# Edge tiles over blocks of 256 nodes with an fp32 node table, in a three-layer graph network on one core

**Profiler page.** The page is one execution under the profiler, slowest core; times in us unless marked ns, Lnnn a source line. Parts: engine busy times, 40 slices in busy tenths (PEclk is TensorE's granted clock), DMA queues, the critical chain, the costliest instruction groups (busy, mean ns, idle before and its releaser), DMA issues. The chain is left out here.

```text
span 9678.2 us, 154872 instructions
## 1 busy us (share of the span) xinstructions
PE 6564.2 (68%) x36760; PEld 4489.8 (46%) x36761; DVE 4040.8 (42%) x8101; ACT 3510.5 (36%) x6893; POOL 7067.7 (73%) x7340
## 2 busy tenths in 40 slices
PE   5777777776677777767756767777768555555555
PEld 5555555444444444444444544444443333333333
DVE  4444444444455444445444333333326333333334
ACT  2222222222222222222222222222225777777776
POOL 3777777776777777777777777777774777777775
PEclk8888888888788888888878888888889777777777
DMA  4555555655455555565535555556557222222222
GB/s 128 157 156 158 156 158 157 157 159 142 114 154 152 153 154 153 151 153 154 160 112 145 167 157 163 164 156 158 158 151 266 54 54 54 54 54 54 54 54 67
DMA packets 916181, 1288.14 MB, mean 133 GB/s; under 512 B 189739, under 2 KB 614198, under 8 KB 915302
## 3 DMA queue, kind: packets, MB, share of 16 engines
q1 hardware_dynamic: 665470, 803.11, 26.4%
q0 software_dynamic: 234672, 481.46, 22.0%
q10 hardware_dynamic: 15840, 0.91, 0.1%
HBM read 853.06 MB, written 433.45 MB: 133 GB/s over the span
## 5 line engine op out<-in xcount | busy, mean ns | idle before, releaser
L827 POOL DMA_INDIRECT agg<-tab_b,agg x5280 | 5090.4, 964 | 1644.2 <-issue 1593.6
L960 PE MATMUL ps<-ident,agg 128*128 128x128 f32 x5280 | 1682.0, 319 | 1890.9 <-DMA agg<-tab_b,agg 1817.9
L1588 DVE TENSOR_TENSOR_SCAN agg<-agg,ps 128x512 f32<-128x512 bf16 x1320 | 1685.2, 1277 | 2611.3 <-PE ps L969 2610.0
L962 PE MATMUL ps<-agg,tab_a 128*128 128x128 bf16 x15840 | 2187.4, 246 | 5.6 <-issue 4.9
L1276 ACT ACTIVATE agg<-ps 128x512 f32<-128x512 f32 x1320 | 788.1, 597 | 3506.3 <-PE ps L962 3482.5
L883 POOL DMA_INDIRECT work<-z_tab,work x1708 | 1611.9, 944 | 576.7 <-issue 499.5
L969 PE MATMUL ps<-agg,w 128*128 128x512 f32 x2640 | 1887.4, 805 | 3.3
L1152 PE MATMUL ps<-tab_a,work 128*128 128x256 f32 x3416 | 1227.7, 522 | 917.0 <-DMA work<-z_tab,work 637.6
L960 PEld LDWEIGHTS ps<-ident,agg 128*128 128x128 f32 x5280 | 846.2, 160 | 2099.0 <-issue 1329.9
L962 PEld LDWEIGHTS ps<-agg,tab_a 128*128 x15840 | 1622.3, 109 | 296.4 <-issue 10.8
L1152 PEld LDWEIGHTS ps<-tab_a,work 128*128 128x128 f32 x3416 | 841.3, 258 | 1303.5 <-DVE tab_a L2030 1109.9
(11 more groups left out here) (248 smaller groups left out, 2597.7 us busy)
## 6 DMA issues: line engine op xcount, KB each, us to landing
agg<-row_two SPq DMA_DIRECT2D x1320, 256.0 KB
scan_rows<-agg SPq DMA_DIRECT2D x1320, 256.0 KB
agg<-tab_b,agg POOLq DMA_INDIRECT x5280
z_tab<-tab_a SPq DMA_DIRECT2D x84, 512.0 KB, 3.9
work<-z_tab,work POOLq DMA_INDIRECT x1708, 2.5
tab_b<-work SPq DMA_DIRECT2D x42, 448.0 KB, 3.0
work<-in_x SPq DMA_DIRECT2D x26, 448.0 KB, 5.1
z_tab<-work SPq DMA_DIRECT2D x14, 512.0 KB, 3.8
```

The source lines that it names most:

```text
L827: g.indirect_dma_start(rows[k][:, t, :], None, tab_b, bass.IndirectOffsetOnAxis(ap=idx[at.h][:, at.j * GT + t:at.j * GT + t + 1], axis=0)) ...
L960: mm(to, rows[at.k][:, t, :], ident[:, :], is_transpose=True, start=True, stop=False)
L962: last = mm(to, tab_a[:, bass.ds(blk[t] * (3 * P) + h * P, P)], hot_t[at.s][:, t * P:(t + 1) * P], start=False, stop=(h == 2))
L1588: v.tensor_tensor_scan(scan[at.s], cuts[at.k], ps[:, 2 + at.s, :], scan[1 - at.s][:, GT * P - 1:GT * P], ALU.min, ALU.max).then_inc(s_scan, 1)
```

**Timings so far.**

| | before |
|---|---|
| median time | 9684.64 us (9679.1 to 9688.71, 3 runs) |
| span of the profiled execution | 9678.2 us |
| GpSimd (POOL) busy | 7067.7 us, 73% |
| TensorE (PE) busy | 6564.2 us, 68% |
| DVE busy | 4040.8 us, 42% |
| ACT busy | 3510.5 us, 36% |

**Reference program.**

```python
def _edge_conv(x, src, dst, W1, b1, W2, b2, n_nodes):
    m = jnp.concatenate([x[dst], x[src] - x[dst]], axis=-1)
    h = jax.nn.relu(m @ W1 + b1) @ W2 + b2
    agg = jax.ops.segment_max(h, dst, num_segments=n_nodes)
    return jnp.where(jnp.isfinite(agg), agg, 0.0)
# three of these, relu between them; x = layernorm(x + result)
# then: msg = x[dst] / deg[row]; agg = segment_sum(msg, src + n * rel)
#       x = layernorm(x + relu(einsum('rij,rnj->ni', w_rel, agg)))
```

**Modification.** Tiles end at blocks of 256 nodes, so there are 1712 tiles (428 groups a layer; the last four groups run outside the loop). A is one fp32 table instead of three bf16 parts, and the passes that split it are gone. For every tile ACT loads the block number into a register and copies the block (128x256) into one of two fixed buffers. The one-hot matrix is fp32 and has two halves, one for each 128 nodes, and TensorE adds A by two fp32 products at fixed addresses. In layer 0 the last edge rows are found for two halves.

```diff
-    NT = -(-((E + NB * (P - 1)) // P) // (GT * LG)) * GT * LG
+    NT = -(-((E + NS * (P - 1)) // P) // HT) * HT
...
 # TensorE, one group
-                    _, blk = nc.values_load_multi_w_load_instructions(
-                        blocks[0:1, bass.ds(at.g * GT, GT)], engines=[PE_ENGINE], min_val=0, max_val=NB,
-                        skip_runtime_bounds_check_because=WHY)
                     pe.wait_ge(s_hot, at.G + 1)
+                    pe.wait_ge(s_tabs, at.G + 1)
...
-                        for h in range(3):
-                            last = mm(to, tab_a[:, bass.ds(blk[t] * (3 * P) + h * P, P)],
-                                      hot_t[at.s][:, t * P:(t + 1) * P], start=False, stop=(h == 2))
+                        for h in range(2):
+                            last = mm(to, tabs[at.s][:, t, h * P:(h + 1) * P],
+                                      hot_t[at.s][:, h, t * P:(t + 1) * P], start=False, stop=(h == 1))
...
-                        last = mm(ps[:, 6 + at.h, at.j * GT + t:at.j * GT + t + 1], ends[at.s][:, t, :], lane1[:, :],
+                        col = at.j * GT + t
+                        last = mm(ps[:, 6 + at.h, 2 * col:2 * col + 2], ends[at.s][:, t, :], lanes[at.h][:, col, :],
...
 # ACT
+            def copy_tables(l, g, s):
+                _, blk = nc.values_load_multi_w_load_instructions(
+                    blocks[0:1, bass.ds(g * GT, GT)], engines=[ACT_ENGINE], min_val=0, max_val=NS,
+                    skip_runtime_bounds_check_because=WHY)
+                for t in range(GT):
+                    last = a_(tabs[s][:, t, :], table[:, bass.ds(blk[t] * W2P, W2P)], ACT.Copy)
+                last.then_inc(s_tabs, 1)
...
                     a_(h1[at.s], ps[:, at.s, :], ACT.Relu).then_inc(s_h1, 1)
+                    if tables:
+                        copy_tables(l, at.g + 2, at.s)
...
 # DVE
-                    v.tensor_scalar(hot_t[at.s], locs[at.k], pidx[:, 0:1], None, ALU.is_equal).then_inc(s_hot, 1)
+                    v.tensor_scalar(hot_t[at.s][:, 0, :], locs[at.k], pidx[:, 0:1], None, ALU.is_equal)
+                    v.tensor_scalar(hot_t[at.s][:, 1, :], locs[at.k], pidx_up[:, 0:1], None, ALU.is_equal
+                                    ).then_inc(s_hot, 1)
...
 # the table stage: the splitting passes of ACT (high_part, mid_part) and DVE (remainder, low_part) go
-                v.tensor_tensor(blocked(afull[s]), blocked(flat[:, 0:CB * P]),
+                v.tensor_tensor(blocked(chunk_of(table, 2 * i + s)), blocked(flat[:, 0:CB * P]),
                                 b1row[:, l:l + 1, :].to_broadcast([P, CB, P]), ALU.add).then_inc(s_af, 1)
```

More of the change, by code:

```diff
@@ L29 @@
 AX_X = mybir.AxisListType.X
-PE_ENGINE = mybir.EngineType.PE
+ACT_ENGINE = mybir.EngineType.Activation
 DVE_ENGINE = mybir.EngineType.DVE
@@ L35 @@
 BIG = 3.3895313892515355e38
-OUT_OF_BLOCK = 255
+OUT_OF_BLOCK = 256
 GT = 4
@@ L51, in gnn_kernel @@
     NB = -(-N // P)
-    NT = -(-((E + NB * (P - 1)) // P) // (GT * LG)) * GT * LG
+    W2P = 2 * P
+    NS = NB // 2
+    NST = NS + 1
+    HT = HG * GT
+    NT = -(-((E + NS * (P - 1)) // P) // HT) * HT
     NG = NT // GT
     NL = NG // LG
-    HT = HG * GT
+    OV = NG - NL * LG
     SENT = NT * P
@@ L65, in gnn_kernel @@
     NO_BLOCK = (NB + 2) * P
+    TAB = (NB + 2) * P + 48 * P
     ROWS = max(q for q in range(1, P + 1) if E % q == 0)
@@ L80, in gnn_kernel @@
     assert N + SRC_OFF + P < 16000 and N <= 1 << 14 and R <= 8
-    assert NB % CB == 0 and NB + 1 <= P and NB % 2 == 0 and NG % LG == 0
+    assert NB % CB == 0 and NB + 1 <= P and NB % 2 == 0 and NG % HG == 0 and NG % 2 == 0 and 2 <= OV <= HG
     TAIL = ERP * P + P - E
@@ L109, in gnn_kernel @@
         agg = sb("agg", [P, NBT * P])
-        tab_a = sb("tab_a", [P, NBT * 3 * P], BF16)
+        tab_a = sb("tab_a", [P, TAB])
         blocks = sb("blocks", [1, NTP], I32)
@@ L114, in gnn_kernel @@
         pidx = sb("pidx", [P, 1])
+        pidx_up = sb("pidx_up", [P, 1])
+        lane_f = sb("lane_f", [P, 1])
         ones = sb("ones", [P, 1])
@@ L151, in gnn_kernel @@
         last_f = a.cut(LC)
-        thr_row = a.cut(NBT)
-        thr_col = a.cut(1, F32, NBT)
+        thr_row = a.cut(NST)
+        thr_col = a.cut(1, F32, NST)
         jbase = a.cut(NQ)
[L155 to L161, removed]
+        full = a.cut(LC * NST).rearrange("p (c b) -> p c b", c=LC)
+        cnt0 = a.cut(1, F32, NST)
+        win_at = a.cut(1, I32, NST)
+        win_i = a.cut(P, I32, NST)
+        win_f = a.cut(P, F32, NST)
+        cnt1 = a.cut(1, F32, NST)
+        start = a.cut(1, F32, NST)
         step_mat = a.cut(P)
         upto_mat = a.cut(P)
[L164 to L170, removed]
+        deg_b = a.cut(1, F32, NS)
+        nt_i = a.cut(1, I32, NS)
+        nt_f = a.cut(1, F32, NS)
+        upto = a.cut(1, F32, NS)
+        shift2 = a.cut(2, F32, NS)
+        iota_j = a.cut(NTP, F32, NS)
+        past = a.cut(NTP, F32, NS)
         blk_f = a.cut(NQ)
@@ L215, in gnn_kernel @@
         rows = [a.cut(GT * P).rearrange("p (t f) -> p t f", f=P) for _ in range(LG)]
-        hot_t = [a.cut(GT * P, BF16) for _ in range(2)]
         h1 = [a.cut(GT * P) for _ in range(2)]
@@ L220, in gnn_kernel @@
         ends = [a.cut(GT * P, BF16).rearrange("p (t n) -> p t n", n=P) for _ in range(2)]
+        end_up = a.cut(HT)
+        end_lo = [a.cut(HT) for _ in range(2)]
+        lanes = [a.cut(2 * HT, BF16).rearrange("p (t f) -> p t f", f=2) for _ in range(2)]
+        a = Area(tab_a, TAB)
+        table = a.cut((NB + 2) * P)
+        hot_t = [a.cut(2 * GT * P).rearrange("p (h e) -> p h e", h=2) for _ in range(2)]
+        tabs = [a.cut(GT * W2P).rearrange("p (t n) -> p t n", n=W2P) for _ in range(2)]
         a = Area(work, WORK)
-        a.at = 2 * CB * P
-        end_at = a.cut(NTP)
+        end_at = a.cut(2 * NTP).rearrange("p (f t) -> p f t", f=2)
         row_base = a.cut(NTP)
-        row_t = a.cut(NTP)
-        blk_hot = a.cut(NQ * NB).rearrange("p (q b) -> p q b", b=NB)
+        row_t = a.cut(2 * NTP).rearrange("p (f t) -> p f t", f=2)
+        blk_hot = a.cut(NQ * NS).rearrange("p (q b) -> p q b", b=NS)
         no_edge = a.cut(NB)
@@ L296, in gnn_kernel @@
         out2 = [a.cut(4 * P) for _ in range(2)]
-        a = Area(tab_a[:, :].bitcast(F32), NBT * 3 * P // 2)
+        a = Area(tab_a, TAB)
         acc = a.cut(NST * W2P)
@@ L381, in gnn_kernel @@
         s_zero = sem("s_zero")
+        s_lane = sem("s_lane")
+        s_tabs = sem("s_tabs")
         s_tick = {e: sem(f"s_tick_{e}") for e in ("pool", "dve", "act", "sp")}
@@ L431, in gnn_kernel @@
         SLOTS = LG
-        PV_CONST = 11
+        PV_CONST = 13
         PV_FULL = PV_CONST + 2
@@ L458, in gnn_kernel @@
         TURNS = [u for u, row in enumerate(STAGES) if row[0] == "turn"]
-        FIRST_TURN = 17
+        FIRST_TURN = 15
         def stage_times():
@@ L493, in __init__ @@
                 self.G = self.g + l * NG
-                self.n = self.i + l * NL
-                self.H = 2 * self.n + self.h
+                self.n = self.i + l * (NL + (1 if self.k < OV else 0))
+                self.H = 2 * self.i + self.h
+                self.before = HG * self.i + self.k // 2 + l * (NG // 2)
         def loop(eng, first, end):
@@ L602, in _ @@
                             store_b(l, i, s)
-                sp.wait_ge(s_lo, NC * (l + 1) + 2)
+                sp.wait_ge(s_af, NC * (l + 1) + 1)
                 if l == 0:
@@ L615, in load_two, with store_body @@
                                  .partition_broadcast(P)).then_inc(s_two[k], 16)
-                def store_body(i, following):
-                    for k in range(LG):
+                def store_body(i, following, many=LG):
+                    for k in range(many):
                         at = Lt(l, i, k)
@@ L623, in store_body @@
                                      h2e[at.s].rearrange("p (t f) -> p t f", f=P)).then_inc(s_st[at.s], 16)
-                        if following is not None:
-                            load_two(following, k)
+                        then = following(k) if callable(following) else following
+                        if then is not None:
+                            load_two(then, k)
                 if l == 0:
@@ L694, in _ @@
                         store_body(i, i + 1)
-                store_body(NL - 1, 0 if l < 2 else None)
+                again = 0 if l < 2 else None
+                store_body(NL - 1, lambda k: NL if k < OV else again)
+                store_body(NL, again, many=OV)
             def root_x(i, s, whole=True):
@@ L815, in _, with gather_body @@
                 if l == 0:
-                    pool.wait_ge(s_lo, NC + 2)
+                    pool.wait_ge(s_af, NC + 1)
                     g.iota(row_base, [[GT * P, NTP // GT], [1, GT]], base=1 - GT, channel_multiplier=0, **exact
                            ).then_inc(s_base, 1)
-                def gather_body(i):
-                    for k in range(LG):
+                def gather_body(i, many=LG):
```

(127 more changed lines are left out.)

49 lines of the change are left out of this document (8 added, 41 removed).

**Outcome.** The edit saved 0.83% of the run time.

The kernel after the change takes 9601.14 us (median of 4 runs, 9592.75 to 9607.98) against 9683.94 us for the kernel before on the same chip: ratio 0.9917, 95% interval 0.9902 to 0.9931, so 83 us or 0.8% faster. About 165 us had been forecast.

The account below looks back on a forecast made before the run. GpSimd's gathers were taken to bound the three edge layers. From 9684.6 us, less 180 for tiles and 10 for table stages, plus 20 to 30 for lost slack, came about 9520 us, range 9460 to 9900.

Parts of the forecast that it names:

- What bounds the loops: Three edge layers: GpSimd, issuing one gather per tile, sets the pace; transposes before the products wait 1817.9 us for gathers.
- What a tile less is worth: Edge layers: 3 x 48 tiles removed, at 1.25 us each of gather and issue, save 180 us on GpSimd.
- Two fp32 comparisons, perhaps 0.7 us more, also hidden: DVE, edge layers: two fp32 comparisons of 512 columns replace one in bf16, perhaps 0.7 us more, hidden.
- The 20 to 30 us set aside for lost slack: Edge loops: 20 to 30 us added to the forecast for some loss where TensorE and the gathers come close.
- ACT's copies hidden: ACT, edge layers: four 128x256 copies a group, 0.496 us each, about 2.0 us; 3.2 of 5.0 us should stay hidden.
- 5.0 us at most, level with the gathers: TensorE, edge layers: four tiles add 1.7 us to a group's 3.3, making 5.0 us at most, level with the gathers.
- The 0.68 us for two fp32 products: TensorE, per tile: two fp32 products, two instructions each, take 0.68 us, from ten such instructions in 1.70 us.
- The way to the other side: Edge layers: TensorE becomes the bound as its clock falls, groups average 5.5 us, ending at 10,010 us; slower given 0.32.
- The gathers of the row ends cover most of the dropped passes, I count 10 us: Table stages: two DVE and two ACT passes a chunk dropped, mostly covered by row-end gathers, saving 10 us.

**Why the prediction was right in direction and half in size.**

The forecast took the gathers on GpSimd as the pace of the three layers, priced a tile at 1.25 us, and took all added work of DVE, ACT and TensorE as hidden behind them; it came to 9520 us, and 9601 us was measured.

**What bounds the loops: right.** After the change TensorE still waits 1578 us for gathers, and GpSimd waits 52 us for the products.

**What a tile less is worth: right, before it was given back.** 144 tiles at 1.25 us were 180 us; at the pace measured before, 1.253 to 1.290 us in the three layers, they are 183.

**"Two fp32 comparisons, perhaps 0.7 us more, also hidden": the step that failed, and the main cause of the result.** Their time was about right: 2 x 0.488 us against 0.358 for the bf16 one of before:

```profile
L1573 DVE TENSOR_SCALAR agg<-agg,pidx 128x512 bf16<-128x512 bf16 x1320 | 472.7, 358 | 40.2 <-PE ps L962 38.3
```

But DVE's time is not what they cost. A gather that meets them waits: in layer 0 gathers that overlap a comparison last 1.054 us, others 0.945, and over the three loops the longer tiles take back 159 of the 183 us. With the same comparisons written so that the output has an odd outer dimension, which makes each one slower (0.86 us), the gathers of layer 0 are at 0.945 us again, the three loops are 136 us shorter and the kernel takes 9480.4 us, 121 us less than the change as made. With the comparisons cut to 2 columns it takes 9472.7 us. The slow form leaves 23 of the 159 us. Layer 1 alone keeps 32: passes of a sort on DVE hold gathers there as well, and why these cost more than before stays open. The forecast took the length of a gather from the kernel before and held it fixed, although the change touched an engine that can lengthen it. The 20 to 30 us set aside for lost slack were meant for TensorE and GpSimd coming close, which did not happen.

**ACT's copies hidden: right.** With the copies cut to 2 columns the kernel takes 9593.0 us, 8 us less, which is within the spread of the runs. One copy takes 0.404 us; 0.496 had been read from a copy of the same shape.

**TensorE "5.0 us at most, level with the gathers": too high.** The timeline after shows a group in layer 1:

```profile
4012.11 0.30 PE L966 MATMUL ps<-ident,agg 128*128 128x128 f32 x1 [1.33 <-DMA agg<-tab_b,agg]
...
4012.25 0.61 PE L968 MATMUL ps<-tab_a 128*128 128x128 f32 x4
...
4012.70 0.27 PE L966 MATMUL ps<-ident,agg 128*128 128x128 f32 x1
...
4014.36 1.02 PE L975 MATMUL ps<-agg,w 128*128 128x512 f32 x2
...
4015.22 0.60 PE L990 MATMUL ps<-ident,agg 128*128 128x128 f32 x4
```

A tile is 0.59 us from transpose to transpose and the group 3.7 us, from 4012.11 to 4015.82, after a wait of 1.33 us for a gather. The granted clock was 1.00 here. The 0.68 us for two fp32 products came from ten instructions in 1.70 us in the kernel before, in a stretch whose granted clock was 0.75; at 1.00, 14 such instructions took 1.73 us there (at 2463.20 us), which would have made it 0.49.

**The way to the other side, a lower clock on a busier TensorE: it went the other way.** Stretch 200 to 2300 us, before and after (busy us of PE, PEld, DVE, ACT and POOL with counts, granted clock, DMA share, GB/s):

```profile
200.00:2300.00 2100.00, 1556.46 (x10888) 1052.11 (x10887) 931.14 (x2618) 510.73 (x942) 1589.43 (x1676) 0.85 0.59 157
```

```profile
200.00:2300.00 2100.00, 1602.87 (x12247) 1291.19 (x12246) 1178.13 (x3366) 970.91 (x2550) 1602.59 (x1633) 0.98 0.58 153
```

The granted clock, a mean over times at 2.4 and at 1.2 GHz, rose from 0.85 to 0.98. TensorE was busy 1603 us of this stretch instead of 1556, and the times that it stood idle for over 2 us fell from 156 to 32. That these waits are what lowered the clock before was not tried.

**"The gathers of the row ends cover most of the dropped passes, I count 10 us": wrong, 49 us.** Layer 0 starts 24 us earlier, and the two stages between the loops are 8.6 and 15.9 us shorter. With two DVE passes a chunk put back the kernel took 9624.1 us, 23 us more; in its trace layer 0 starts 18 us later and the two stages are 2.8 and 7.0 us longer. Between the loops the passes were not hidden behind the row-end gathers but lengthened them: 1.065 and 1.109 us before, 0.955 and 0.948 after, which for 98 gathers each is 10.8 and 15.8 us. This error and the failed step are of opposite sign, so by luck the total looks better than the parts.

**What to carry to other kernels.**

Where an engine that issues gathers is the bound, an instruction on another engine can cost time without ever being waited for: ask of every changed DVE instruction whether it lengthens the gathers, and read the mean of a gather beside its median. A gain in the number of items is worth their price only if the price stays; here it rose by 0.03 us a tile and took back 159 of 183 us. A slower DVE form that leaves the gathers alone can be the faster kernel, as 0.86 us comparisons for 0.49 us ones were worth 121 us.

**What the runs showed of the hardware.**

A comparison on DVE lengthens a gather only if it meets a part of the gather's 0.94 us. In layer 0 after the change, pairs of the fp32 comparisons that began 0.2 to 0.3 us into a gather left both it and the next one alone (+0.01 and 0.00 us), and those that began 0.7 to 0.8 us into one left it alone and made the next one 0.24 us longer. The bf16 comparison of before, 0.33 us, did so only if it began in the last part of the time from one gather to the next (1.1 us or more after its start, +0.10 us).

A comparison is longer too where it meets a gather at one moment: the 26 that began 0.5 to 0.6 us into a gather of layer 0 took 0.60 us themselves instead of 0.46, and the bf16 ones of before 0.48 instead of 0.33.

A pass of `tensor_tensor` over two operands in SBUF held gathers as well, with 1.79 us for 0.94 in the kernel before. The Trainium skill, page "SBUF — State Buffer", section "Who interferes with whom", says that a DVE instruction with two SBUF inputs contends with a GpSimd instruction that reads SBUF, and infers that `tensor_tensor` takes only the read side and does not stall the writing of descriptors. The 1.79 us gather agrees with the first, as these gathers take their row numbers from SBUF (`endrow`), and so do the 0.36 to 0.55 us by which two such passes a chunk, put back into the kernel after, lengthened gathers. Whether it is the reading or the writing of descriptors that waits, no row shows.
